# Gathers that index with the ids themselves, and one GpSimd root per step for three

### What does this kernel compute?

```python
x = turns[input_ids]                                   # gather, 8 numbers a token
emb = einsum((x[..., None] ** arange(5)), poly) + pos_table
h = (emb - mean(emb)) * rsqrt(var(emb) + 1e-12) * gamma + beta
n = layernorm(h)                                       # "second norm", eps 1e-5
attn1, attn2 = softmax(q1 k1 * s), softmax(q2 k2 * s)  # 12 heads of 16
out = (attn1 - lam * attn2) @ v1
rms = rsqrt(mean(out * out) + 1e-6)                    # root mean square
h = h + (out * rms * norm_w) @ W_proj + b_proj
m = layernorm(h)                                       # norm ahead of the router, eps 1e-5
top = argmax(m @ Wg + bg)
h = h + (gelu(m @ W1[top] + b1[top]) @ W2[top] + b2[top])
```

### What does the change do?

The gather no longer copies its two columns of ids into a tile of its own and waits for the copy: the indirect DMA reads `ids`. The roots of second norm (R2, slot 11), router norm (R3, slot 10) and root mean square (rms, slot 1) leave their slots; `roots` stands at slot 0 of every step, for all three at once. The aggregates of VectorE write halves of one tile `mvs`; consumers read `rs[:, 0]`, `rs[:, 1]`, `rs[:, 2]`. The root of the first norm (R1) keeps its slot. Readers and writers of the shared tiles now wait on the step's count of `var_set`, `rs_set` and `nb2_set`.

```diff
-POOL_PLAN = {"SO": (1, -3), "VL": (0, 0), "rms": (1, -3), "scatter": (7, -5), "R2": (11, 3), "XL": (5, 2), "R1": (7, 3),
-             "gather": (2, 4), "R3": (10, -3), "H0": (8, 3), "PW": (10, 4), "X3L": (4, -4)}
+POOL_PLAN = {"SO": (1, -3), "VL": (0, 0), "scatter": (7, -5), "XL": (5, 2), "R1": (7, 3),
+             "gather": (2, 4), "H0": (8, 3), "PW": (10, 4), "X3L": (4, -4)}
+def upto(groups, per):
+
+    return per * max(0, min(groups, NG))
...
+            def roots(at):
+
+                n = at.const - FIRST + 1
+                ge(pool, S["nb2_set"], 2 * (n - 1))
+                ge(pool, S["mv2_set"], upto(at.const + 3, GB))
+                ge(pool, S["mv3_set"], upto(at.const - 3, GB))
+                ge(pool, S["xn_set"], upto(at.const + 2, GB))
+                ge(pool, S["xh_set"], upto(at.const + 2, GB))
+                ge(pool, S["xn3_set"], upto(at.const - 4, GB))
+                ge(pool, S["h1_set"], upto(at.const - 3, GB))
+                pool.tensor_scalar(var[:, 0:2, :], mvs[:, :, :, 1], 1.0, 1e-5, ALU.mult, ALU.add).then_inc(S["var_set"], 1)
+                pool.tensor_scalar(nb2[:, 0, :], mvs[:, 0, :, 0], -1.0, 0.0, ALU.mult, ALU.add).then_inc(S["nb2_set"], 1)
+                ge(pool, S["sq_set"], upto(at.const - 2, GB))
+                pool.tensor_scalar(var[:, 2, :], sumsq[:, :], 1.0 / D, 1e-6, ALU.mult, ALU.add).then_inc(S["var_set"], 1)
+                pool.wait_ge(S["var_set"], 2 * n)
+                pool.tensor_tensor(rs[:, :, :], var[:, :, :], mhalf[:, :, :], ALU.pow).then_inc(S["rs_set"], 1)
+                pool.wait_ge(S["nb2_set"], 2 * n - 1)
+                pool.wait_ge(S["rs_set"], n)
+                pool.tensor_tensor(nb2[:, 1, :], nb2[:, 0, :], rs[:, 0, :], ALU.mult).then_inc(S["nb2_set"], 1)
...
-                if due("rms"):
-                    off = POOL_PLAN["rms"][1]
-                    rsqrt(rms, sumsq[:, :], S["sq_set"], at.val(off, GB, GB), (S["rq_set"], at.val(off, 1, 1)),
-                          S["rms_set"], 1e-6, 1.0 / D)
-                if due("R2"):
-
-                    off = POOL_PLAN["R2"][1]
-
-                    ge(pool, S["xh_set"], at.val(off, GB, 0))
-                    ge(pool, S["xn_set"], at.val(off, GB, 0))
-                    norm_terms(rs2, mv2, nb2, at, off, S["mv2_set"], S["v2_set"], S["rs2_set"], S["nb2_set"])
+                if slot == 0:
+                    roots(at)
...
-                    apart(pool, turns_in[c], at.turned(off - 3, 32) if at.active(off - 3) else 0)
-                    pool.tensor_copy(idx[:, c, :], ids[:, bass.ds(at.val(off, GB, 0), GB)]).then_inc(S["idx_set"], 1)
-
                     ge(pool, S["pw_ready"], at.val(off, 1, -2))
-                    apart(pool, S["idx_set"], at.val(off, 1, 1))
                     for b in range(GB):
                         pool.indirect_dma_start(
                             out=turn[:, c, b, :], out_offset=None, in_=turns,
-                            in_offset=bass.IndirectOffsetOnAxis(ap=idx[:, c, b:b + 1], axis=0))\
+                            in_offset=bass.IndirectOffsetOnAxis(ap=ids[:, at.val(off, GB, b):at.val(off, GB, b) + 1], axis=0))\
                             .then_inc(turns_in[c], 16)
-                if due("R3"):
-
-                    off = POOL_PLAN["R3"][1]
-                    rsqrt(rs3, mv3[:, :, 1], S["mv3_set"], at.val(off, GB, GB), (S["v3_set"], at.val(off, 1, 1)),
-                          S["rs3_set"], 1e-5)
...
                         if due(f"sq{b}"):
 
                             off = ACT_PLAN[f"sq{b}"][1]
-                            ge(act, S["rq_set"], at.val(off, 1, 0))
+                            ge(act, S["var_set"], 2 * (at.const - FIRST + 1))
...
-                        ge(dve, S[f"v{name}_set"], at.val(off, 1, 0))
-                        ge(dve, S[used], at.val(off, n, 0))
+                        if name == "1":
+                            ge(dve, S["v1_set"], at.val(off, 1, 0))
+                            ge(dve, S["e1_set"], at.val(off, GB, 0))
+                        else:
+                            ge(dve, S["var_set"], 2 * (at.const - FIRST + 1))
+                            ge(dve, S["nb2_set"], 2 * (at.const - FIRST) + 1)
                         aggregate(st, mv, at, off, S[f"st{name}_set"], S[f"mv{name}_set"])
...
-                    ge(dve, S["rms_set"], at.val(off, 1, 1))
+                    ge(dve, S["rs_set"], at.const - FIRST + 1)
...
-                    ge(dve, S["rs3_set"], at.val(off, 1, 1))
+                    ge(dve, S["rs_set"], at.const - FIRST + 1)
```

More of the change, by code:

```diff
@@ L195, in build @@
         normw = sb("normw", [P, 2], F32)
-        mhalf = sb("mhalf", [P, GB], F32)
+        mhalf = sb("mhalf", [P, 3, GB], F32)
         wst = sb("wst", [P, 2, WC], F32)
@@ L202, in build @@
         wgs = sb("wgs", [P, 2, 2, EXPERTS], F16)
-        idx = sb("idx", [P, 3, GB], I32)
         turn = sb("turn", [P, 3, GB, TURNS], F32)
@@ L210, in build @@
         mv1 = sb("mv1", [P, GB, 2], F32)
-        mv2 = sb("mv2", [P, GB, 2], F32)
-        mv3 = sb("mv3", [P, GB, 2], F32)
+        mvs = sb("mvs", [P, 2, GB, 2], F32)
+        mv2, mv3 = mvs[:, 0], mvs[:, 1]
+        var = sb("var", [P, 3, GB], F32)
+        rs = sb("rs", [P, 3, GB], F32)
         bst2 = sb("bst2", [P, GB, 6], F32)
@@ L215, in build @@
         rs1 = sb("rs1", [P, 2, GB], F32)
-        rs2 = sb("rs2", [P, 2, GB], F32)
-        rs3 = sb("rs3", [P, 2, GB], F32)
         nb2 = sb("nb2", [P, 2, GB], F32)
-        rms = sb("rms", [P, 2, GB], F32)
         sumsq = sb("sumsq", [P, GB], F32)
@@ L309, in build @@
         names = ("x_in_done emb_in consts_in w_in wqkv_set ones_set pads_set setup_pool ids_t ids_x ids_done "
-                 "setup_dve w_scaled small_set idx_set pw_set pw1 pw2 pw_ready f1_ready pwT_ready f2_ready "
-                 "emb_set st1_set mv1_set v1_set rs1_set e1_set gm_set h0_set hb_set st2_set mv2_set v2_set "
-                 "rs2_set nb2_set xn_set xh_set xs_set f3_ready xT_ready f4_ready qkh_set qkl_set v_ready v_set "
+                 "setup_dve w_scaled small_set pw_set pw1 pw2 pw_ready f1_ready pwT_ready f2_ready "
+                 "emb_set st1_set mv1_set v1_set rs1_set e1_set gm_set h0_set hb_set st2_set mv2_set "
+                 "nb2_set xn_set xh_set xs_set f3_ready xT_ready f4_ready qkh_set qkl_set v_ready v_set "
                  "vl_set vl_ones lam_in lam_set scr_w1 scr_w2 s_ready s_used nm_ready nmT_set t_ready p_ready pv_done o_set ko_ready rc_set "
-                 "o1_set rc2_set o2_set oo_set sq_set rq_set rms_set oh_set os_set kt_ready oT_set kp_ready h1_set "
-                 "st3_set mv3_set v3_set rs3_set xn3_set x3h_set x3_set kg_ready gT_set gl_ready lg_set top_set "
+                 "o1_set rc2_set o2_set oo_set sq_set oh_set os_set kt_ready oT_set kp_ready h1_set "
+                 "st3_set mv3_set xn3_set x3h_set x3_set kg_ready gT_set gl_ready lg_set top_set "
                  "hit_set best_set chosen_set rk_ready wh2_set slot_set taken_set total_ready id_set bg_split one_set "
                  "waits_apart b1_ready table table_set pads_out ffn_in w1h_set w2h_set ffn_set tT_ready xe_set "
-                 "u_ready g_set hh_set hl_set dn_ready ysum_set token_set y_set").split()
+                 "u_ready g_set hh_set hl_set dn_ready ysum_set token_set y_set var_set rs_set").split()
         S = {n: sem(n) for n in names}
@@ L470, in _ @@
             setup(pool.memset(ones16[:, :], 1.0))
-            setup(pool.memset(mhalf[:, :], -0.5))
+            setup(pool.memset(mhalf[:, :, :], -0.5))
             setup(pool.memset(one_row[:, :], 0.0))
             setup(pool.memset(powers[:, :, :, 0:1], 1.0))
+            setup(pool.memset(mvs[:, :, :, :], 1.0))
+            setup(pool.memset(sumsq[:, :], 1.0))
+            setup(pool.memset(var[:, :, :], 1.0))
             setup(pool.iota(token_no[:, :], pattern=[[P, NB]], base=0, channel_multiplier=1))
@@ L485, in _ @@
                                      pattern=[[1, P]], channel_multiplier=-1))
-            assert nsetup == 15
+            assert nsetup == 18
             for c in range(3):
@@ L491, in _ @@
             pool.memset(row[3][:, :, IDW:ROW].bitcast(I32), NO_TOKEN).then_inc(S["small_set"], 1)
-            pool.memset(idx[:, :, :], 0).then_inc(S["small_set"], 1)
-            pool.wait_ge(S["small_set"], 6)
             pool.wait_ge(S["ids_done"], 1)
@@ L500, in rsqrt @@
                 ge(pool, mid_sem[0], mid_sem[1])
[L501 to L512, removed]
+                pool.tensor_tensor(dst[:, 1, :], dst[:, 0, :], mhalf[:, 0, :], ALU.pow).then_inc(done, 1)
+            def roots(at):
[16 more added lines that the diff above has]
+                pool.tensor_tensor(nb2[:, 1, :], nb2[:, 0, :], rs[:, 0, :], ALU.mult).then_inc(S["nb2_set"], 1)
             def low(dst, src, high_set, value, done):
@@ L647, in _ @@
         def _(pe):
-            pe.wait_ge(S["setup_pool"], 15)
+            pe.wait_ge(S["setup_pool"], 18)
```

(21 more changed lines are left out.)

### What does the profiler show before the change?

How to read it: one execution, slowest core, us unless ns; L and a number is a source line. 1 busy time by engine, 2 the same in 40 slices (tenths; PEclk the granted TensorE clock), 3 DMA queues, 4 the chain that set the end, 5 groups by cost and what they waited for, 6 DMA issues and landing times.

```text
span 966.4 us, 35167 instructions
## 1 busy us (share of the span) xinstructions
PE 813.4 (84%) x11931; PEld 635.9 (66%) x11932; DVE 750.3 (78%) x2085; ACT 635.3 (66%) x1409; POOL 588.2 (61%) x1055
## 2 busy tenths in 40 slices
PE   1677999999998989899899998865179999999994
PEld 0445677676776767677677776553168787788884
DVE  2667899999999999999999998754556666666663
ACT  0336788888888888878888888656344444445451
POOL 6855778888888888888888875334502232323232
PEclk9969999999999999999999999777579999999998
DMA  3477557666665766765776666454232222323220
GB/s 86 77 112 119 110 107 145 132 127 133 139 113 144 134 127 128 130 141 123 133 139 119 139 145 121 102 172 127 95 111 86 84 93 75 100 75 96 79 80 6
DMA packets 157315, 108.82 MB, mean 113 GB/s; under 512 B 17652, under 2 KB 146790, under 8 KB 157174
## 3 DMA queue, kind: packets, MB, share of 16 engines
q1 hardware_dynamic: 141554, 79.94, 40.1%
q0 software_dynamic: 9504, 19.68, 7.5%
q10 hardware_dynamic: 6116, 7.36, 2.6%
HBM read 59.91 MB, written 47.20 MB: 111 GB/s over the span
## 4 chain that ended last, share of the span: by engine, by line
PE 36%; POOL 34%; issue 11%; DMA 6%; DVE 5%; ACT 3%; SPq 2%; ACTq 1%; POOLq 1%; DVEq 0%
PE s_bank L868 6%; PE t_bank L868 6%; PE o_bank L880 6%; PE misc L880 5%; POOL routed L563 4%; DMA Qs_all<-nmT 4%; POOL turn L587 4%; POOL rs L501 3%; PE misc L683 2%; POOL h L607 2%; PE misc L727 2%; POOL hb L609 2%; POOL Vl L543 2%; POOL e L601 2%; PE o_bank L830 2%
## 5 line engine op out<-in xcount | busy, mean ns | idle before, releaser
L950 ACT ACTIVATE probs<-t_bank 128x512 f32<-128x512 f32 x384 | 226.9, 594 | 107.0 <-PE t_bank L803 98.0
L1196 DVE TENSOR_REDUCE nm<-s_bank 128x4 f16<-128x512 f32 x384 | 254.3, 679 | 31.7 <-PE s_bank L790 28.5
L637 POOL DMA_INDIRECT out_dram<-xn,tokens x70 | 72.8, 1040 | 187.4 <-DVE xn L1440 176.0
L727 PE MATMUL misc<-xT,wqkv 128*128 128x256 f16 x960 | 128.4, 284 | 11.8 <-DVE o L1294 4.7
L727 PEld LDWEIGHTS misc<-xT,wqkv 128*128 128x128 f16 x960 | 92.0, 101 | 35.0 <-issue 10.5
L803 PE MATMUL t_bank<-Qs_all,Ks_all 49*128 49x128 f16 x1536 | 77.4, 221 | 15.7 <-DMA Qs_all<-nmT 9.8
L790 PE MATMUL s_bank<-Ks_all,Qs_all 48*128 48x128 f16 x1536 | 79.1, 223 | 13.3 <-DVE nm L1196 13.3
L587 POOL DMA_INDIRECT turn<-in_L_tok_turns_dram,idx x64 | 65.5, 1023 | 34.6 <-POOL idx L582 24.8
L563 POOL DMA_INDIRECT routed<-row,slot_i x64 | 64.0, 999 | 36.3 <-DVE slot_i L1312 20.0
L1422 DVE CAST Qs_all<-probs 128x512 f16<-128x512 f32 x105 | 47.2, 449 | 48.4 <-ACT probs L1064 48.4
L891 ACT ACTIVATE xT<-misc 128x768 f16<-128x768 f16 x50 | 40.6, 812 | 67.1 <-PE misc L683 67.1
(11 more groups left out here) (187 smaller groups left out, 2003.9 us busy)
## 6 DMA issues: line engine op xcount, KB each, us to landing
Qs_all<-qk_dram SPq DMA_DIRECT2D x192, 96.0 KB
Ks_all<-qk_dram SPq DMA_DIRECT2D x192, 96.0 KB
row<-routed SPq DMA_DIRECT2D x35, 400.0 KB, 3.1
qk_dram<-qkh SPq DMA_DIRECT2D x32, 256.0 KB
qk_dram<-qkl SPq DMA_DIRECT2D x32, 256.0 KB
qk_dram<-qkh SPq DMA_DIRECT2D x32, 128.0 KB, 2.0
qk_dram<-qkl SPq DMA_DIRECT2D x32, 128.0 KB, 2.2
hb<-in_L_ffn_W_dram ACTq DMA_DIRECT2D x1, 2304.0 KB, 19.8
```

The lines of the kernel that those rows point to most:

```text
L727: mm = pe.matmul(m[:, half * GT:half * GT + GT], wqkv[:, r, part, t * P:t * P + P], xT[:, k, :], start=i == 0, stop=i == len(TERMS) - 1)
L950: nc.scalar.activation(probs[k % PROBS][:, :], t_bank[k % 2][:, :], ACT.Exp, scale=SCALE)\
L1196: V.tensor_reduce(nm[at.par(off)][:, b, k % 2, 4 * (cc // 2):4 * (cc // 2) + 4], s_bank[k % 2][:, :].rearrange("n (i m) -> n i m", i=4), A ...
```

### What were the times without the change?

| what | value |
|---|---|
| measured time, median of 3 | 970.38 us (967.92 to 971.03) |
| the profiled execution | 968.5 us, span 966.4 us |
| busy: PE, VectorE (DVE) | 813.4 us (84%), 750.3 us (78%) |
| busy: ScalarE (ACT), GpSimd (POOL) | 635.3 us (66%), 588.2 us (61%) |
| chain that ended last, by engine | PE 36%, POOL 34%, issue 11%, DMA 6%, DVE 5% |
| chain from 409 to 460 us | POOL pieces and issue, one behind the other |

### What was expected?

GpSimd was taken to bound the 32-group pipeline's step, with VectorE close behind. A step of 18.49 us would become about 17.9, 0.6 saved times 32 is 19 us, the expert phase unchanged: 952 us, range 936 to 972.

### What happened to the run time?

The kernel needs nearly the same time, 0.27% less.

The kernel with the change takes 965.99 us (median of 19 runs, 962.94 to 970.58), beside 968.9 us of the kernel before in as many runs (965.61 to 972.36). The ratio is 0.9973, with a 95% interval of 0.9961 to 0.9986: faster by 0.27%, where 952 us had been forecast. The time lies inside the stated range of 936 to 972 us, but 2.9 us came of the 18 forecast, and a change of less than 0.3% had been given a chance of 0.11.

A forecast was written before the change was run, and what follows sets the result against it.

The forecast's parts named there:

- The forecast of 19 us: In the 32-group pipeline: a step of 18.49 us becomes about 17.9, 0.6 us saved, times 32.
- GpSimd set the step before: In the 32-group pipeline: the chain from 409 to 460 us runs over GpSimd and its issue, setting the 18.49 us step.
- the copy of the ids ahead of the gather: On GpSimd before the gather: indexing with the ids leaves 0.2 us of the 0.84 us waiting and takes 0.8 away.
- a root's price is partly fixed: GpSimd's roots: three at about 0.7 us each, 2.1 together, become one of six elements at 0.7 to 1.7 us.
- GpSimd was to lose 1.4 to 2.4 us of work a step: GpSimd's step: 0.8 us from the ids copy, 0.6 to 1.6 from roots and one tensor_scalar fewer; falls to 16.1 to 17.1.
- VectorE has a limit near 17.9 us a step: In the pipeline: VectorE's busy 17.54 us plus some remaining waits for the score matmuls gives a step of about 17.9 us.
- VectorE takes over from GpSimd: In the pipeline: GpSimd's step of 16.1 to 17.1 us falls below VectorE's 17.54, so VectorE sets the step.
- The count of 32 steps: In the 32-group pipeline: the 0.6 us saved a step was multiplied by 32, giving 19 us.
- The way to the slower side: Merged roots stall GpSimd behind VectorE's last aggregate and ScalarE's last square; 0.2 us a step net, 977 us; slower: chance 0.15.

### Why was the prediction wrong?

**The main cause.** The forecast of 19 us was 32 steps, each 0.6 us shorter. By one trace of each kernel there were 22 steps to shorten, each became 0.37 us shorter, and 6.2 us were lost again in other ways: 8.1 - 6.2 = 1.9 us. So three things of like size took the gain: ten steps too many in the count (10 x 0.6 = 6.0 us), a step 0.23 us longer than forecast (22 x 0.23 = 5.1 us), and losses that the sum had at nothing (6.2 us).

**Why a step lost only 0.37 us.** GpSimd lost 1.71 us of work a step, and the step lost 0.37, because the difference came back as a wait. Ahead of GpSimd's scatter there was a gap of 0.17 us before the change, with no wait in it, and one of 1.51 us after it, in nearly every step, in which it waits for the slots (the rows that the tokens go to) that VectorE works out. VectorE reaches them behind a copy of two numbers per partition, and the copy ends 0.03 us behind the end of a subtraction on GpSimd: it takes 0.16 us where GpSimd does nothing, 0.43 us in the changed kernel, and 1.22 us with the merged roots alone. So GpSimd holds up VectorE, and VectorE then GpSimd: a ring. That the ring sets the step is shown by the merged roots alone: GpSimd idles 1.51 us there too, has 17.30 us of work in place of 16.61, and the step is 18.81 us in place of 18.12; the kernel took 976.67 us. With the copy moved to ScalarE the step of the changed kernel fell to 17.77 us, and that of the kernel before stayed at a median of 18.50.

The ring is the smaller part of the matter, though. With the copy gone GpSimd still waits 1.21 us at the scatter, since VectorE's own list is nearly as long as the ring: by these runs an estimate of 17.8 to 17.9 us a step, its waits for TensorE included. And with the copy moved in both kernels the change was worth 1.9 us (966.31 to 964.4), no more than with the copy in place: the steps in which TensorE waits for a small DMA then took more.

The Trainium skill, page "SBUF — State Buffer", section "Who interferes with whom", names a mechanism that fits: VectorE and GpSimd share a pair of SBUF ports as an exclusive lock, a copy inside SBUF can take it in a mode that uses both ports, and whichever instruction comes second waits for the whole of the other. This case's traces agree: the copy ends with a GpSimd instruction at 424.89 against 424.86 us before the change, at 423.59 against 423.57 after it. That it is the port which holds the copy, no run here shows by itself.

**What was right.** That GpSimd set the step before: with the copy of the token numbers taken off VectorE the median step hardly moved, 18.50 us in place of 18.49. That the copy of the ids ahead of the gather was worth 0.8 us: GpSimd's work without it is 17.52 us in place of 18.32, by the gathers changed alone. That a root's price is partly fixed: 0.72 us for two elements, 1.36 for six, so an estimate of 0.16 us an element and 0.4 fixed. GpSimd was to lose 1.4 to 2.4 us of work a step, and lost 1.71. That VectorE has a limit near 17.9 us a step fits the estimate above, in part by luck: the 17.5 us that I started from hold time in which VectorE only stands.

**The step that failed** was that VectorE takes over from GpSimd and the step becomes about 17.9 us; it became 18.12 us, set by the ring. I took VectorE's busy time of 17.5 us as its work and asked whether GpSimd was below it. But part of that busy time is VectorE standing at GpSimd's instructions, which grows or shrinks with where the two lists meet. With the gathers changed alone it shows how far: GpSimd's work at 17.52 us, and yet steps of 18.48 and 19.04 us and a time of 970.15 us, no gain at all. The row that could have told it was in the profile before: the copy of two numbers with a mean of 0.365 us, when other operations of that size take 0.15.

```profile
L1269 DVE COPY row<-token_no 128x2 int32<-128x2 int32 x32 | 11.7, 365 | 0.0
```

**The count of 32 steps was wrong as well.** In the kernel before, steps of about 18.49 us are found from 146 to 555 us, 22 of them. In the first steps only the second norm's root, of the three, has work to do, and the nine steps at the end have lengths of their own, 4.9 to 23.7 us. So the shorter step gave 22 x 0.37 = 8.1 us.

**Most of the 8.1 us was given back in places the sum had not looked at.** By the two traces: the first slots come 3.1 us later, because the merged root runs with six elements from the first step on, where two or none are wanted (the first gather is issued at 7.50 us in place of 4.91, below). Steps in which TensorE waits for a small DMA come four times in place of twice, and the middle, from the 1st to the 23rd slots, is 4.7 us longer than 22 undisturbed steps in place of 1.8. Everything behind the 23rd group, the expert phase with it, differs by +0.2. Sum: -8.1 + 3.1 + 2.9 + 0.2 = -1.9, against -2.0 us of span and -2.9 of the medians.

```profile
4.91 1.16 POOL L587 DMA_INDIRECT turn<-in_L_tok_turns_dram,idx  x1 [0.47 <-POOL idx L582]
```

With the first steps' roots cut to what they need, the first slots came 3.9 us earlier than in the changed kernel and the median was 964.26 us, which is not clear of the changed kernel's noise. With the last steps' roots cut too, the first slots came 3.0 us earlier and the median was 962.36 us, 3.6 us below the changed kernel and clear of its noise. So the merged root does cost time in the first and last steps; how it divides between first and last steps is not shown.

**The way to the slower side** that I gave, a stall of the merged root behind VectorE's last aggregate and ScalarE's last square, did not come: in the middle the root starts without a wait. The stall came at the scatter.

**What stays open:** why the small DMA is late in more steps when the step gets shorter. With the copy on ScalarE the changed kernel's middle is 8.4 us longer than 22 undisturbed steps, all but 0.3 of it in steps with such a wait; the waits themselves are 3.6 us. It took 964.4 us though its undisturbed step is 0.35 us shorter. One trace stands for each kernel, and the first slots of two kernels with the same fill lie 1.5 us apart.

### What carries over to other kernels?

Where VectorE and GpSimd both fill a step, an operation of VectorE that takes several times as long as others of its size can be a hidden wait for the other engine, as the copy here (0.43 to 1.22 us for 0.16). What follows from it can close into a ring: then neither engine's work alone sets the step, and a wait that stays the same while the work in front of it changes gives it away, here 1.51 us with 16.61 and with 17.30 us of work. Before you credit the ring with all that is missing, see what the step is without it, here 17.77 us for 18.12. Count only the steps that have the length you want to shorten, and look at what the new operation costs in the first steps, where the old ones had nothing to do. Merging small operations pays by their fixed part only, here by estimate 0.4 us of a root of 0.72.

### What did the runs show that was not expected?

- Two parts that together make the kernel faster (ratio 0.9973) make it no faster (1.001) and slower (1.0104) when each is done alone. Each moves the place where GpSimd's subtraction meets VectorE's copy: 0.43 us of copy with both, up to 1.2 with the gathers alone or the roots alone. With the roots alone, 4.3 us more up to the first slots come on top.
- VectorE's subtraction of two SBUF tensors also stretched, from a median of 349 ns before to 508 ns after; no run here took it apart. The Trainium skill, page "SBUF — State Buffer", section "Who interferes with whom", says that a VectorE operation with two SBUF inputs contends with a GpSimd instruction that reads SBUF.
